# Order of two interleaved sequences from planned times with stage-dependent pace

### Which function is being tuned?

```python
h = _layernorm(x) * (1 + ca) + sa
x = x + ga * _L0_attn_ref(h, ...)    # softmax(A1) - lam * softmax(A2), causal
h = _layernorm(x) * (1 + cb) + sb
x = x + gb * _L0_ffn_ref(h, ...)     # argmax picks one of 64 in each of 8 blocks
...
h = _layernorm(x) * (1 + ca) + sa
x = x + ga * _L1_attn_ref(h, ...)    # causal, 16 heads of 64
h = _layernorm(x) * (1 + cb) + sb
x = x + gb * _L1_ffn_ref(h, ...)     # for l in range(2): local attention, gated GELU
```

### What does the change do?

`BEHIND` goes from 36.0 to 38.25. Every planned time of a stream passes through `slowed`, which is piecewise linear: a stage that began at AT in the old plan begins at a later time in the new one, and inside it time runs 1.4 times as long (chains, tails, norms, local projections), 1.45 times (proj1, proj2), 5.1/4.8 = 1.0625 times (att0, att1, att2) or unchanged (mod, norm0, qkv0 and the two local attentions). att1 and att2 are again aligned to whole cells of att0. Both sequences get the same mapping. The instructions and their semaphores are the same; only their order within each engine's queue can differ.

```diff
-BEHIND = 36.0
+BEHIND = 7.5 * 5.1
...
+def side_by_side():
+
+    slower = {"end0": 1.4, "norm1": 1.4, "ffn0": 1.4, "norm2": 1.4, "proj1": 1.45, "proj2": 1.45, "rest": 1.4, "norm3": 1.4}
+    slower.update({name + str(l): 1.4 for name in ("shift", "tail", "gate") for l in range(DEPTH)})
+    slower.update({f"norm{4 + l}": 1.4 for l in range(DEPTH)}, **{f"proj{3 + l}": 1.4 for l in range(DEPTH)})
+    slower.update({name: 5.1 / WIDE.step for name in ("att0", "att1", "att2")})
+    names, table, at = sorted(AT, key=AT.get), [], 0.0
+    for name, after in zip(names, names[1:] + [None]):
+        if name in ("att1", "att2"):
+            at += (began - at) % 5.1
+        pace = slower.get(name, 1.0)
+        table.append((AT[name], at, pace))
+        if name == "att0":
+            began = at
+        at += pace * (AT[after] - AT[name]) if after else 0.0
+    return table
+
+
+SIDE_BY_SIDE = side_by_side()
+
+
+def slowed(at):
+    start, begins, pace = [row for row in SIDE_BY_SIDE if row[0] <= at or row[0] == 0.0][-1]
+    return begins + pace * (at - start)
...
 def run_all(streams):
-    for _ in merged(*streams, behind=BEHIND):
+    for _ in merged(*[map(slowed, s) for s in streams], behind=BEHIND):
         pass
```

### What did one profiled run look like?

How to read it: one execution, slowest core, us unless ns; L and a number is a source line. 1 busy time by engine, 2 the same in 40 slices (tenths; PEclk the granted TensorE clock), 3 DMA queues, 4 the chain that set the end, 5 groups by cost and what they waited for, 6 DMA issues and landing times. The chain is left out here.

```text
span 754.4 us, 15891 instructions; the slowest of 8 cores (748.6 to 754.4 us)
## 1 busy us (share of the span) xinstructions
PE 594.6 (79%) x6260; PEld 399.1 (53%) x6260; DVE 472.5 (63%) x1077; ACT 388.6 (52%) x1116; POOL 167.2 (22%) x231
## 2 busy tenths in 40 slices
PE   2878899967867879899998997966878767786746
PEld 2545666645543455566565674554554445454533
DVE  2374777764976767567566567865783775585632
ACT  1335777843322344673663863635737726764622
POOL 0112121011016205105225000421431242241000
PEclk9989999988988989999999998996999997999997
DMA  8900000000000000000000000020020020020000
GB/s 217 311 4 2 1 3 2 2 1 1 2 0 1 0 1 1 2 3 1 2 2 0 2 2 1 1 50 1 2 50 1 1 50 1 2 50 1 16 1 14
DMA packets 6071, 15.19 MB, mean 20 GB/s; under 512 B 941, under 2 KB 3373, under 8 KB 5486
## 3 DMA queue, kind: packets, MB, share of 16 engines
q1 hardware_dynamic: 5998, 14.18, 6.7%
HBM read 9.99 MB, written 0.52 MB: 14 GB/s over the span
## 5 line engine op out<-in xcount | busy, mean ns | idle before, releaser
L845 ACT ACTIVATE s_probs<-ps,s_nm 128x384 f32<-128x384 f32 (+3 forms) x256 | 134.1, 532 | 67.1 <-DVE s_nm L1135 65.6
L1135 DVE TENSOR_REDUCE s_nm<-ps 128x1 f32<-128x384 f32 (+3 forms) x256 | 112.7, 481 | 46.9 <-PE ps L493 46.8
L489 PE MATMUL ps<-s_k,s_q 64*128 64x384 f32 (+3 forms) x512 | 101.7, 487 | 2.8 <-ACT s_q L905 1.5
L575 PE MATMUL ps<-s_turn,s_v 128*32 128x128 f32 (+1 forms) x1280 | 92.0, 282 | 13.6 <-DVE s_turn L1152 13.0
L1152 DVE COPY s_turn<-ps 128x512 f32<-128x512 f32 (+1 forms) x112 | 68.5, 611 | 52.1 <-PE ps L530 50.3
L530 PE MATMUL ps<-ident,s_probs 64*128 64x64 f32 x1536 | 73.3, 232 | 31.6 <-ACT s_probs L845 31.3
L530 PEld LDWEIGHTS ps<-ident,s_probs 64*128 64x128 f32 x1536 | 58.9, 141 | 63.5 <-issue 60.3
L865 ACT COPY s_turn<-ps 128x512 f32<-128x512 f32 (+1 forms) x112 | 58.9, 525 | 55.8 <-PE ps L530 55.3
L575 PEld LDWEIGHTS ps<-s_turn,s_v 128*32 128x32 f32 (+1 forms) x1280 | 67.4, 125 | 25.0 <-ACT s_turn L865 10.8
L1004 POOL COPY s_blank<-s_sums 128x512 f32<-128x512 f32 x32 | 19.6, 612 | 215.1 <-DVE s_sums L1100 215.1
L1015 POOL TENSOR_TENSOR s_o<-s_turn 128x256 f32<-128x256 f32 x64 | 48.8, 784 | 73.5 <-DVE s_turn L1192 73.4
(11 more groups left out here) (167 smaller groups left out, 1019.6 us busy)
## 6 DMA issues: line engine op xcount, KB each, us to landing
s_o<-s_v SPq DMA_DIRECT2D x4, 512.0 KB, 4.4
w1qkv<-in_w1qkv_dram SPq DMA_DIRECT2D x1, 1536.0 KB, 10.5
wqkv<-in_wqkv_dram SPq DMA_DIRECT2D x1, 1536.0 KB, 14.0
s_o<-s_v SPq DMA_DIRECT2D x4, 384.0 KB, 6.0
s_o<-in_wmod_dram SPq DMA_DIRECT2D x2, 384.0 KB, 5.5
gw<-in_gw_dram SPq DMA_DIRECT2D x1, 682.0 KB, 16.7
s_k<-in_masks_dram SPq DMA_DIRECT2D x1, 544.0 KB, 10.0
s_x<-in_x_dram SPq DMA_DIRECT2D x2, 256.0 KB, 10.2
```

The costliest lines, as they stand in the source:

```text
L489: pe.matmul(st.bank(e)[:, at:at + n], st.q[half, to_q, qt * P:(qt + 1) * P], st.k[half, tile, 0:n], start=True, stop=False)
L575: ins = pe.matmul(st.bank(2)[rows:rows + A.out, qt * P:(qt + 1) * P], v, part, start=(kt == 0), stop=(kt == qt))
L845: ins = act.activation(st.probs[:, 2 * (k % 2) + e, at:at + width], st.bank(e)[:, at:at + width], ACT.Exp, bias=st.nm[:, col:col + 1], sca ...
L1135: ins = dve.tensor_reduce(st.nm[:, col:col + 1], st.bank(e)[:, at:at + n], AX.X, ALU.max, negate=True)
```

### How long did it take before?

| | |
|---|---|
| median of 3 runs | 759.88 us (757.26 to 768.5) |
| profiled execution | 756.24 us |
| its span on the slowest core (6) | 754.4 us (cores 748.6 to 754.4) |
| PE busy (matmul) | 594.6 us, 79% |
| DVE busy | 472.5 us, 63% |
| ACT busy | 388.6 us, 52% |
| POOL busy | 167.2 us, 22% |
| granted TensorE clock, core 6 | 0.938 |

### Faster or slower?

New time over old: 1.0393, so slower.

The kernel with the change takes 787.41 us (median of 4 runs, 786.69 to 787.83) against 758.75 us, a ratio of 1.0393 with a 95% interval of 1.037 to 1.0416: 3.9% slower. The ratio is a little above the quotient of these two times, since one of the four runs before, 768.5 us, was in a slower state of the chip and is left out of it.

What follows compares the result with a forecast made beforehand. The prediction took TensorE as nearest to a limit but not at it, with chain latency only partly exposed. From 759 us it subtracted 5 (idle filled), 4 (less time alone) and 2 (local phase) for 748 us, range 733 to 764.

Steps and rivals of the forecast that it cites:

- chains take longer than planned: First sequence's chain after attention 0 to its first rotation product: 30.5 planned units take 40.9 us, attention's ratio being 1.25.
- an order planned with longer chains is faster: Whole plan: chains stretched 1.4 against 1.06 queue about 1.3 times as many attention cells beside each; 748 us from 759.
- idle time filled: Between 130 and 330 us, extra attention cells fill TensorE's idle time between dependent chain steps: 5 of 38 us back.
- shorter time alone: At the end, the distance is some 29.4 old units instead of 36, so 6.6 fewer run alone: 4 us gained.
- favoured local attention: Local phase, 204.8 us: local attention keeps 1.0 and is favoured over projections, which may give 2 us more.
- TensorE is not at its limit: Between 130 and 330 us, TensorE is nearest to a limit but not at it: busy 162.1 of 200 us.
- 0.74 for overlapped units: Closing stretch: units that overlap cost about 0.74 per sequence, against at most 1.32 for units run alone.
- way to the other side: Local phase: attention cells queue ahead of ready projection steps, extra 10% on 205 us, 776 us; slower by over 2%: 0.13.

### Why was the prediction wrong?

The prediction forecast 748 us, 1.4% faster; the kernel takes 787.4 us, 3.9% slower. The step that failed is the one from "chains take longer than planned" to "an order planned with longer chains is faster": of its three gains, 5 us (idle time filled) was a loss of 5, 4 us (shorter time alone) came to nothing, and 2 us (favoured local attention) was a loss of 14 to 16.

**The main cause.** The plan is no clock. It only fixes in which order each engine's queue holds the steps of two sequences, and the new paces put attention steps that must still wait ahead of ready steps of the other sequence's chain. Two places make 25 of the 30 us of the loss. Local attention, left at pace 1.0 beside chains at 1.4, costs 14 to 16 us: with it at 1.35 and all else as in the change the kernel took 771.1 instead of 787.4 us, and with the old relation in the whole local phase 773.0 us. Rest and norm3 at 1.4 cost 10.8 us: stretched alone, on top of a plan that stretches every other stage by 1.0625 (the uniform plan), they took the kernel from 761.2 to 772.0 us. The uniform plan by itself takes 4 us more than the 757.2 us before; it also has attention 1 one cell late, by a rounding in the alignment. The stretched earlier chains and projections, with their own alignment of attention 1 and 2, add 1 us. So the steps from kernel to kernel are 4.0, 10.8, 1.0 and 14.4 us, from 757.2 to 787.4 us. The local paces cost 9 us when they alone are put on the uniform plan (770.1 us), so about 5 of their 14 us arise only together with the others.

How it happens can be read in the local phase, from TensorE and ScalarE during the first sequence's first gated feed-forward, while the second is in local attention. The kernel before:

```profile
570.54 0.48 ACT L845 ACTIVATE s_probs<-ps,s_nm,s_rn 128x128 f32<-128x128 f32 x1
...
571.13 1.28 ACT L962 ACT_TABLE_LOAD   x1
...
573.04 1.04 PE L510 MATMUL ps<-s_k,s_q 64*64 64x64 f32 x32
...
575.68 1.98 PE L733 MATMUL ps<-s_hT,gw 128*128 128x512 f32 x4
...
579.70 0.63 PE L543 MATMUL ps<-ident,s_blank 128*128 128x128 f32 x4
```

The kernel after, 26 lines further down in the source:

```profile
588.67 0.64 PE L530 MATMUL ps<-masks,identb 64*64 64x512 bf16 x4 [1.95 <-ACT s_probs L871]
589.10 1.92 PE L536 MATMUL ps<-s_k,s_q 64*64 64x64 f32 x32
...
593.14 1.28 ACT L988 ACT_TABLE_LOAD   x1
594.43 1.27 ACT L988 ACTIVATE s_q<-ps,cols 128x512 f32<-128x512 f32 x2
...
595.57 1.09 PE L755 MATMUL ps<-s_hT,gw 128*85 128x512 f32 x2
...
597.40 1.28 ACT L871 ACT_TABLE_LOAD   x1
598.70 0.46 ACT L871 ACTIVATE s_probs<-ps,s_nm,s_rn 128x128 f32<-128x128 f32 x1
...
600.28 1.09 PE L569 MATMUL ps<-ident,s_blank 128*128 128x128 f32 x4 [3.62 <-ACT s_probs L871]
601.16 1.06 PE L759 MATMUL ps<-s_hT,gw 128*128 128x512 f32 x1
```

Before, the linear half of the feed-forward (L733) stands ahead of the attention's transposition of its spread-out sums (L543), and neither waits. After, the transposition (now L569) is first. It needs an exp of a later head; on ScalarE that exp stands behind three GELUs and two table loads, and the GELUs wait for the gate matmuls (L755). So TensorE idles for 3.62 us, and the next feed-forward matmul (L759), which needs only the first GELU and had it by 595.7 us, starts at 601.16 us behind the blocked one. The same 3.62 us stand before the same transposition in the second feed-forward, at 730.26 us. With local attention at 1.35 no such transposition stands between the gate matmuls and the linear half of that feed-forward. One comes ahead of the gate matmuls (which start at 591.94 us there), and it hardly waits:

```profile
588.52 0.63 PE L569 MATMUL ps<-ident,s_blank 128*128 128x128 f32 x4 [0.16 <-ACT s_probs L871]
```

From 480 us on in the kernel before and from 490 us on in the others, two kinds of TensorE's idle time set the change apart: in front of the norms' transpositions (L470 before, L496 after), which wait for VectorE, and in front of the transposition of the spread-out sums (L543 before, L569 after). Total us, times and longest, in the kernel before, in the kernel after, and with local attention at 1.35:

```profile
PE ps L470 <- DVE s_tmp L1084: 6.3, 3, 5.2
PE ps L543 <- ACT s_probs L845: 2.2, 3, 1.2
```

```profile
PE ps L496 <- DVE s_tmp L1110: 12.3, 4, 5.2
PE ps L569 <- ACT s_probs L871: 7.8, 3, 3.6
```

```profile
PE ps L496 <- DVE s_tmp L1110: 7.9, 4, 5.2
PE ps L569 <- ACT s_probs L871: 4.7, 9, 1.1
```

With the old relation in the local phase they are 5.8 and 2.4 us.

The other place looks the same. With rest and norm3 alone stretched, a normalization whose inputs were ready stood 2.4 us on VectorE behind a maximum of the other sequence's attention, and the transposition of the normalized y started 5.9 us after y was complete (2.4 us on the uniform plan), behind one more attention step whose exp was late. The Trainium skill, "Perfetto Trace Analysis", section "Sequencer Loop", says that an instruction is pushed into its engine's queue and waits there for its semaphores. The trace agrees: in these places ready instructions start only behind the one that waits, 2.4 to 5.9 us after their inputs.

The two table loads take 1.28 us each. The Trainium skill, "ScalarE: Activation LUTs", section "What ACT_TABLE_LOAD costs", gives 1283 ns for the load and adds some 1380 ns of drain for every switch. The trace agrees with the load and shows no such drain: the load starts at 593.14 us, 0.01 us after the exp's last instruction ends, and the GELU at 594.43 us, 0.01 us after the load.

The waits cost twice. Around them the granted clock is lower, 0.71 from 586 to 603 us, where it was 0.88 in the stretch shown of the kernel before (569 to 583 us): 32 local score matmuls take 1.92 us at 589.10, against 1.04 us in the kernel before, which is close to the ratio of TensorE's two levels, 1.2 and 2.4 GHz. The stretches of this overlap, from the second sequence's first local rotation product to the first sequence's first one of the second round, show it in the granted clock (columns: window, length, busy us of TensorE, its loads, VectorE, ScalarE, GpSimd, then clock, DMA share, GB/s). Before, and after:

```profile
527.00:592.00 65.00, 51.50 (x578) 33.15 (x570) 43.10 (x100) 40.63 (x121) 17.46 (x25) 0.97 0.07 16
```

```profile
539.00:623.00 84.00, 62.29 (x768) 41.85 (x767) 48.87 (x115) 51.21 (x160) 18.73 (x28) 0.90 0.05 12
```

The clock is 0.90 instead of 0.97. The two stretches do not hold the same work: the longer one has 190 more matmuls. Over the kernel, TensorE's busy time is 608.9 instead of 594.6 us for the same 6260 matmuls, nearly half of the 31.1 us that the span grew. The clock accounts for it: 594.6 us at 0.938 would be 610 us at 0.915, an estimate.

**Point by point.**

- *TensorE is not at its limit, and chains stretch more than attention beside them.* Held: it was busy 162.1 of 200 us between 130 and 330 us. But from a stretch that is measured under one order it does not follow that an order planned with it is faster; that was the step from the observation to the gain.
- *More attention cells beside a chain fill its idle time, 5 us gained.* Failed. TensorE is busy 161.9 us in the same 200 us, and all chains and projections before rest, stretched by 1.4 and 1.45, add 1 us (773.0 us, against 772.0 us with only rest and norm3 stretched on the uniform plan). Without the 10.8 us of rest and norm3 the 773.0 us would be 762.2, an estimate, and still 5 us over the kernel before: the term was 5 us of loss, not of gain. The number of cells beside a chain was fixed by the distance, 7.5; the stretch only used them up earlier. That the tails after the last attention of layer 1 (rest and norm3) would lose 10.8 us was not seen at all.
- *A shorter distance leaves 6.6 units fewer to run alone, 4 us gained.* Only the shorter stretch came, and it was mis-sized. The time that the second sequence runs alone is read from the last group of feed-forward matmuls of each sequence; in the kernel before, and after:

```profile
703.48 2.94 PE L738 MATMUL ps<-gw,s_k 128*128 128x128 f32 x24 [0.28 <-DVE s_k L1349]
746.53 2.94 PE L738 MATMUL ps<-gw,s_k 128*128 128x128 f32 x24 [0.84 <-DVE s_k L1349]
```

```profile
739.08 2.94 PE L764 MATMUL ps<-gw,s_k 128*128 128x128 f32 x24 [0.26 <-DVE s_k L1375]
777.56 2.94 PE L764 MATMUL ps<-gw,s_k 128*128 128x128 f32 x24 [0.84 <-DVE s_k L1375]
```

They are 38.5 instead of 43.1 us apart: 4.6 us less, where 6.6 units at 1.32 would be 8.7 us. (59 units in 78.9 us are 1.34, and the 0.74 for overlapped units was given without a working; by it they cost 4.9 us, so nothing is left of the gain.) And the first sequence's last feed-forward lost more than that. From the end of its norm's statistics to its last matmul group it took 27.4 instead of 19.4 us (684.06 and 711.71 us are the starts of the copy behind the statistics), with the 3.62 us wait at 730.26 us in it. At those statistics the sequences are even further apart than before, 50.9 instead of 47.5 us (731.59 and 762.62 us in the second). With local attention at 1.35 the last groups are 37.6 us apart and the first sequence takes 18.7 us.
- *Favoured local attention gives 2 us.* The wrong sign, and the largest error: it costs 14 to 16 us. The prediction named this very way to the other side, with its cells ahead of ready steps of the other sequence and about 20 us, and gave it too little weight. It did not name the 10.8 us of rest and norm3, so even this way ended at 776 us and not at 787 us. The trace before held a hint: of the stretches read, the local phase had the largest ratio of real to planned time, 1.59 (128.6 units in 204.8 us), and local attention was in it, but the new plan left just this stage unstretched.

What stays open: that the blocked steps are the cause within the two places is read from the traces; no run moved a single blocked step and nothing else. The run with rest and norm3 alone stretched comes close, as TensorE's order in it differs from the uniform one for some 45 us only. The 4 us of the uniform plan were not taken apart, and its late attention 1 was not undone.

### What carries over to other kernels?

A static order of two interleaved streams is judged by its inversions: for each pair of stages that meet, look whether a step that still waits for another engine is put ahead of a step that is ready, and count the wait of the whole engine, not of the step. Relative pace between the stages that meet is what counts, so leaving one stage out of a new scale moves it against all the others. In this kernel the sensitive stages were the norms, whose short chains pass through VectorE, and the gated feed-forward, whose table loads delay the other sequence's exps. A plan that is aligned by a remainder of decimal fractions should be printed and looked at: here a whole cell slipped in. A ratio of real to planned time tells how long things take in the present order, and is no evidence that planning with it gives a better one.

### What did the runs show of the hardware?

Short waits of TensorE were followed by matmuls at about half the speed: 16 mix matmuls took 1.97 instead of 1.09 us after 4.04 us of idle time (granted clock 0.66 from 472 to 482 us), 32 local scores 1.92 instead of 1.04 us after idle times of 2.88 and 1.95 us. With rest and norm3 alone stretched, 32 matmuls of an output projection took 6.72 instead of 3.74 us after 5.29 us of idle time. A reorder with the same matmuls changed TensorE's busy time by 2.4% (608.9 against 594.6 us).
